# Layer-1 self-attention and feed-forward: value weights and small rows loaded in another place and order, last output product and feed-forward by row tile, rounding on VectorE and ScalarE

### What does this kernel compute?

```python
x = x + _L1_attn_ref(_layernorm(x), Wq, bq, Wk, bk, Wv, bv, Wo, bo, pk, pv)
x = x + _L1_ffn_ref(_layernorm(x), w1, b1, w2, b2)

def _L1_attn_ref(...):             # 16 heads of 32, 4 prefix keys
    q = x @ Wq + bq
    k = concat([x @ Wk + bk, pk]); v = concat([x @ Wv + bv, pv])
    scores = where(causal_mask, -inf, q @ k.T / HEAD_DIM ** 0.5)
    attn = softmax(only the 64 largest of each row of scores)
    return (attn @ v) @ Wo + bo

def _layer_norm(x):
    xc = x - mean(x); return xc * rsqrt(mean(xc * xc) + 1e-5)
def _activation_quant(x):
    scale = 127.0 / clip(max(abs(x), axis=-1), 1e-5)
    return clip(round(x * scale), -128, 127) / scale
def _weight_quant(w):
    scale = clip(mean(abs(w)), 1e-8)
    return clip(round(w / scale), -1, 1) * scale
def _bitlinear(x, w, b):
    return _activation_quant(_layer_norm(x)) @ _weight_quant(w).T + b
def _L1_ffn_ref(...):              # 512 -> 2048 -> 512
    return _bitlinear(gelu(_bitlinear(x, w1, b1)), w2, b2)
```

### What was edited?

- The value weights of self-attention (wv, 1 MB) get a place in the memory of cross-attention's split weights (w_hi, w_lo), which are done with once keys and values are made, and are fetched there, between the output weights of cross-attention and the feed-forward weights.
- In the self-attention stage the biases (rows) come first with a semaphore of their own, then cols, wq, the prefix values and keys, wk and wo. TensorE waits for rows and wv before the values, and for the other small transfers before the first scores. The transfers of b1 and b2 wait until both row tiles' values are made.
- The output product has no stage of its own. Half of row tile 0's product is put among the twelve steps, its other half and its bias at their end, and row tile 1's at the start of the feed-forward stage.
- The feed-forward goes through row tile 0, then row tile 1, as far as the transposed input. Gelu is issued for 512 columns at a time, and the statistics over the hidden row of one tile are taken between the scalings of the other.
- Rounding the hidden row: before, VectorE made three passes over 2048 columns; now VectorE makes two passes over each half, ScalarE a third that takes the rounding constant away again and writes bf16, and transposes, copies and the second product go by halves of 1024. The bias b2 is added to x ahead of the product.
- Each row tile of x is stored as soon as it is done, in the same stage.

```diff
-        self.w_hi, self.w_lo = t.sb("w_hi", [P, 2, CC, GW], F32R), t.sb("w_lo", [P, 2, CC, GW], F32R)
+        with ExitStack() as early:
+            t2 = Tiles(nc, early, "cross1")
+            self.w_hi, self.w_lo = t2.sb("w_hi", [P, 2, CC, GW], F32R), t2.sb("w_lo", [P, 2, CC, GW], F32R)
+        self.next_wv = t.sb("next_wv", [P, HC, HID])
...
+        self.wv_loaded = t.sem("wv_loaded")
...
-        self.w = {n: t.sb(n, [P, HC, HID]) for n in ("wq", "wk", "wv", "wo")}
+        self.w = {n: t.sb(n, [P, HC, HID]) for n in ("wq", "wk", "wo")}
...
     def load(self, sp, T):
-        for i, name in ((2, "wv"), (0, "wq"), (1, "wk"), (3, "wo")):
+        def load_weight(name):
             sp.dma_start(self.w[name][:], T[name + "_s1"].rearrange("(k p) n -> p k n", p=P))\
-              .then_inc(self.loaded[i], 16)
-        sp.dma_start(self.rows[:], T["rows_s1"]).then_inc(self.small_loaded, 16)
+              .then_inc(self.loaded[name], 16)
+
+        sp.dma_start(self.rows[:], T["rows_s1"]).then_inc(self.rows_loaded, 16)
         sp.dma_start(self.cols[:], T["cols_s1"]).then_inc(self.small_loaded, 16)
+        load_weight("wq")
         sp.dma_start(self.pv[:], T["pv"]).then_inc(self.small_loaded, 16)
         sp.dma_start(self.kT[:, :, S:SK], T["pkT"]).then_inc(self.small_loaded, 16)
-
-
-def self_attention_1(nc, T, c, fw, weights, rows_ready):
+        load_weight("wk")
+        load_weight("wo")
...
@@ -2220,6 +2190,7 @@
             @block.sync
             def _(sp):
                 weights.load(sp, T)
+                sp.wait_ge(v_done, QT)
                 fw.load_rows(sp, T)
...
                 def values(q):
                     for k in range(HC):
-                        nc.tensor.matmul(o_ps[:, q, :], xnT[:, k, q * P:(q + 1) * P], w["wv"][:, k, :],
+                        nc.tensor.matmul(o_ps[:, q, :], xnT[:, k, q * P:(q + 1) * P], wv[:, k, :],
                                          start=(k == 0), stop=False)
                     nc.tensor.matmul(o_ps[:, q, :], c["ones"][0:1, :], rows[:, 0, :],
...
                 ahead.turn(nc, pe, 0)
                 pe.wait_ge(ahead.copied, 1)
-                pe.wait_ge(loaded[2], 16)
-                pe.wait_ge(small_loaded, 64)
+                pe.wait_ge(wv_loaded, 16)
+                pe.wait_ge(weights.rows_loaded, 16)
                 values(0)
...
                 pe.wait_ge(masks_made, 1)
+                pe.wait_ge(small_loaded, 48)
                 score(0)
...
+                def rows_of_tile0(half):
+                    pe.wait_ge(stored, half + 1)
+                    for k in (2 * half, 2 * half + 1):
+                        nc.tensor.matmul(o_ps[:, 0, :], attnT[:, k, 0:P], w["wo"][:, k, :], start=(k == 0), stop=False)
+
                 for s in range(NS):
                     if s + 1 < NS:
                         score(s + 1)
+                    if s == len(SLOTS) + 1:
+                        pe.wait_ge(loaded["wo"], 16)
+                        rows_of_tile0(0)
                     turn(s)
                     output(s)
+                rows_of_tile0(1)
+                nc.tensor.matmul(o_ps[:, 0, :], c["ones"][0:1, :], rows[:, 1, :], start=False, stop=True)
...
-                act.wait_ge(small_loaded, 64)
+                act.wait_ge(small_loaded, 48)
...
-        output_projection(nc, c, "out4", attnT, HC, w["wo"], [(loaded[3], 16)], rows[:, 1, :])
-
-
-def feed_forward_1(nc, c, fw):
-
-
-
+        feed_forward_1(nc, c, fw, out, o_ps, attnT, w["wo"], rows[:, 1, :])
...
+def feed_forward_1(nc, c, fw, out, rows_ps, attnT, wo, bo):
+
+
+
+    HALF = INNER // 2
...
+        @block.sync
+        def _(sp):
+            rows_of_out = out.rearrange("a (t p) n -> p (a t) n", p=P)
+            for q in range(QT):
+                sp.wait_ge(x_done, q + 1)
+                sp.dma_start(rows_of_out[:, q, :], x[:, q, :]).then_inc(stored, 16)
+            sp.wait_ge(stored, 16 * QT)
+
+        @block.gpsimd
+        def _(pool):
+            nc.gpsimd.memset(back[:], -ROUND).then_inc(back_made, 1)
 
         @block.scalar
         def _(act):
             def token_rstd(n):
-                q = slice(n % QT, n % QT + 1)
+                q = slice(n // 2 % QT, n // 2 % QT + 1) if n < 2 * QT else slice(n % QT, n % QT + 1)
                 act.wait_ge(moments_done, n + 1)
-                nc.scalar.activation(logvar[:, q], mv[:, n % QT, 1:2], ACT.Ln, bias=c["eps5"][:]).then_inc(log_done, 1)
+                nc.scalar.activation(logvar[:, q], mv[:, q, 1], ACT.Ln, bias=c["eps5"][:]).then_inc(log_done, 1)
                 act.wait_ge(log_done, n + 1)
                 nc.scalar.activation(rstd[:, q], logvar[:, q], ACT.Exp, scale=-0.5).then_inc(rstd_done, 1)
 
-            def copy_turned(target, n, chunks):
-                act.wait_ge(a_turned, n + 1)
-                nc.scalar.activation(target, turned[:, 0:chunks, :], ACT.Copy).then_inc(a_copied, 1)
-
-            for n in range(2 * QT):
-                token_rstd(n)
             for q in range(QT):
-                copy_turned(aT1[:, :, q * P:(q + 1) * P], q, HC)
+                token_rstd(2 * q)
+                token_rstd(2 * q + 1)
+                act.wait_ge(in_turned, q + 1)
+                nc.scalar.activation(aT1[:, :, q * P:(q + 1) * P], turned[:, q, 0:HC, :], ACT.Copy).then_inc(in_copied, 1)
             for q in range(QT):
-                act.wait_ge(h_ready, 4 * q + 4)
-                nc.scalar.activation(h[:, q, :], h[:, q, :], ACT.Gelu).then_inc(gelu_done, 1)
+                for n in range(4):
+                    cols = slice(n * CH, (n + 1) * CH)
+                    act.wait_ge(h_ready, 4 * q + n + 1)
+                    nc.scalar.activation(h[:, q, cols], h[:, q, cols], ACT.Gelu).then_inc(gelu_done, 1)
             nc.scalar.preload_act_table_set("natural_log_exp_and_others")
             for q in range(QT):
                 token_rstd(2 * QT + q)
+            act.wait_ge(back_made, 1)
             for q in range(QT):
-                copy_turned(aT2[:, :, q * P:(q + 1) * P], QT + q, NI)
+                for half in range(2):
+                    n, cols = 2 * q + half, slice(half * HALF, (half + 1) * HALF)
+                    act.wait_ge(rounded, n + 1)
+                    at_least(act, h_turned, n - 1)
+                    nc.scalar.activation(hq[:, cols], h[:, q, cols], ACT.Identity, bias=back[:]).then_inc(h_quantised, 1)
+                for half in range(2):
+                    n = 2 * q + half
+                    act.wait_ge(h_turned, n + 1)
+                    nc.scalar.activation(aT2[:, 8 * half:8 * half + 8, q * P:(q + 1) * P], turned[:, half],
+                                         ACT.Copy).then_inc(h_copied, 1)
 
         @block.tensor
         def _(pe):
+            for k in range(HC):
+                nc.tensor.matmul(rows_ps[:, 1, :], attnT[:, k, P:S], wo[:, k, :], start=(k == 0), stop=False)
+            nc.tensor.matmul(rows_ps[:, 1, :], c["ones"][0:1, :], bo, start=False, stop=True).then_inc(rows_done, 1)
             for q in range(QT):
-                pe.wait_ge(a_ready, q + 1)
-                at_least(pe, a_copied, q)
+                pe.wait_ge(in_ready, q + 1)
                 for k in range(HC):
-                    last = nc.tensor.transpose(turned[:, k, :], hq[:, k * P:(k + 1) * P], fw.identb[:])
-                last.then_inc(a_turned, 1)
-            for q in range(QT):
-                pe.wait_ge(a_copied, q + 1)
+                    last = nc.tensor.transpose(turned[:, q, k, :], inq[:, q, k * P:(k + 1) * P], fw.identb[:])
+                last.then_inc(in_turned, 1)
+                pe.wait_ge(in_copied, q + 1)
                 for n in range(4):
                     at_least(pe, h_ready, 4 * (q - 1) + n + 1)
                     for k in range(HC):
                         last = nc.tensor.matmul(y_ps[:, n, :], aT1[:, k, q * P:(q + 1) * P],
                                                 w1q[:, k, n * CH:(n + 1) * CH], start=(k == 0), stop=(k == HC - 1))
                     last.then_inc(y1_done, 1)
+            pe.wait_ge(h_ready, 8)
             for q in range(QT):
-                pe.wait_ge(a_ready, QT + q + 1)
-                pe.wait_ge(a_copied, QT + q)
-                for k in range(NI):
-                    last = nc.tensor.transpose(turned[:, k, :], hq[:, k * P:(k + 1) * P], fw.identb[:])
-                last.then_inc(a_turned, 1)
-            for q in range(QT):
-                pe.wait_ge(a_copied, QT + q + 1)
-                pe.wait_ge(h_ready, 8)
-                for k in range(NI):
-                    last = nc.tensor.matmul(y_ps[:, q, :], aT2[:, k, q * P:(q + 1) * P], w2q[:, k, :],
-                                            start=(k == 0), stop=(k == NI - 1))
+                for half in range(2):
+                    n = 2 * q + half
+                    pe.wait_ge(h_quantised, n + 1)
+                    at_least(pe, h_copied, n - 1)
+                    for k in range(8):
```

(160 more changed lines are left out.)

2 lines of the change are left out of this document (removed).

### What does the profiler show before the change?

The page is one execution under the profiler, slowest core; times in us unless marked ns, Lnnn a source line. Parts: engine busy times, 40 slices in busy tenths (PEclk is TensorE's granted clock), DMA queues, the critical chain, the costliest instruction groups (busy, mean ns, idle before and its releaser), DMA issues. The chain is left out here.

```text
span 1893.6 us, 32311 instructions
## 1 busy us (share of the span) xinstructions
PE 1705.6 (90%) x10530; PEld 1325.3 (70%) x10530; DVE 1094.4 (58%) x2631; ACT 1117.2 (59%) x2315; POOL 285.6 (15%) x206
## 2 busy tenths in 40 slices
PE   7689999999999999999999999879999999865554
PEld 6478888888888888888874846467777777443222
DVE  3455565566555556655641521567777767338966
ACT  5467777777777777777760411146666666327622
POOL 2000000000000000000000000035555555402900
PEclk9799999999999999999999999989999999875557
DMA  7000000000000000000026033132222222530000
GB/s 270 13 6 4 7 6 3 6 6 6 3 6 3 6 6 6 3 6 3 4 92 233 1 129 127 34 78 67 73 68 74 67 67 68 215 114 1 2 1 11
DMA packets 53762, 89.41 MB, mean 47 GB/s; under 512 B 9489, under 2 KB 19225, under 8 KB 52514
## 3 DMA queue, kind: packets, MB, share of 16 engines
q1 hardware_dynamic: 53090, 87.65, 15.0%
q10 hardware_dynamic: 576, 0.52, 0.1%
HBM read 60.88 MB, written 0.52 MB: 32 GB/s over the span
## 5 line engine op out<-in xcount | busy, mean ns | idle before, releaser
L437 PE MATMUL cross_pc_ps<-layer_ctx_hl,cross_pt_hi 128*128 128x512 f32 x1024 | 371.3, 402 | 1.9 <-DVE cross_pt_lo L589 1.8
L589 DVE TENSOR_TENSOR cross_pt_lo<-cross_t_ps,cross_pt_hi 128x512 fp32r<-128x512 f32 x256 | 165.6, 686 | 333.2 <-ACT cross_pt_hi L532 333.2
L439 PE MATMUL cross_pc_ps<-layer_ctx_hl,cross_pt_lo 128*128 128x256 f32 x1024 | 287.0, 280 | 0.0
L437 PEld LDWEIGHTS cross_pc_ps<-layer_ctx_hl,cross_pt_hi 128*128 128x128 f32 x1024 | 192.4, 188 | 47.8 <-ACT cross_pt_hi L532 2.5
L1960 DVE TENSOR_REDUCE cross_chunk_max<-cross_ps 128x1 f32<-128x512 f32 (+1 forms) x256 | 172.0, 685 | 86.5 <-PE cross_ps L1560 84.5
L439 PEld LDWEIGHTS cross_pc_ps<-layer_ctx_hl,cross_pt_lo 128*128 128x128 f32 x1024 | 193.3, 189 | 3.7
L1711 ACT ACTIVATE cross_probs<-cross_ps 128x512 f32<-128x512 f32 x256 | 145.4, 595 | 83.1 <-PE cross_ps L1590 75.9
L520 ACT ACTIVATE cross_probs<-cross_probs,cross_negmax 128x512 f32<-128x512 f32 x256 | 183.7, 732 | 2.3 <-DVE cross_negmax L611 2.3
L499 ACT ACTIVATE cross_sq_hi<-cross_k_ps 128x512 fp32r<-128x512 f32 x128 | 76.5, 598 | 170.5 <-PE cross_k_ps L396 170.5
L600 DVE CUSTOM_DVE_ANT_0 cross_probs<-cross_s_ps,cross_rrms 128x512 f32<-128x512 f32 x256 | 165.9, 684 | 17.0 <-PE cross_s_ps L417 9.1
L1416 POOL TENSOR_TENSOR cross_halves<-cross_probs 128x512 f32<-128x512 f32 x120 | 152.5, 1297 | 12.7 <-ACT cross_probs L1711 12.7
(11 more groups left out here) (393 smaller groups left out, 3596.8 us busy)
## 6 DMA issues: line engine op xcount, KB each, us to landing
cross_stacks<-cross_k_hi SPq DMA_DIRECT2D x256, 64.0 KB, 2.0
cross_stacks<-cross_k_lo SPq DMA_DIRECT2D x128, 64.0 KB, 2.0
queries_wq<-in_wq SPq DMA_DIRECT2D x4, 1024.0 KB, 8.9
queries_raw<-in_ctxT SPq DMA_DIRECT2D x4, 1024.0 KB, 8.0
queries_raw<-in_ctx SPq DMA_DIRECT2D x4, 1024.0 KB, 5.7
layer_rows_w<-in_wo SPq DMA_DIRECT2D x4, 1024.0 KB, 8.1
layer_wide_w<-in_wq_s SPq DMA_DIRECT2D x4, 1024.0 KB, 13.3
layer_rows_w<-in_wo_s SPq DMA_DIRECT2D x1, 4096.0 KB
```

The source lines that it names most:

```text
L437: nc.tensor.matmul(pc_ps[:, q, :], pt_hi[:, q, cols], ctx_hl[:, tile, :], start=(tile == 0), stop=False)
L439: last = nc.tensor.matmul(pc_ps[:, q, 0:CD], pt_lo[:, q, cols], ctx_hl[:, tile, 0:CD], start=False, stop=(tile == NT - 1))
L589: nc.vector.tensor_tensor(pt_lo[:, q, :], t_ps[:, q, :], pt_hi[:, q, :].bitcast(F32), ALU.subtract).then_inc(ptlo_done, 1)
```

### How long did it take before?

| what | value |
|---|---|
| time, median of 3 (lowest to highest) | 1895.77 us (1895.36 to 1899.71) |
| the profiled execution: its time | 1895.31 us |
| the profiled execution: its span | 1893.6 us |
| TensorE matmul busy | 1705.6 us (90%) |
| VectorE busy | 1094.4 us (58%) |
| ScalarE busy | 1117.2 us (59%) |
| GpSimd busy | 285.6 us (15%) |
| mean granted TensorE clock | 0.934 |
| stage of self-attention begins, ends | about 1655, 1821 us into the span |
| output product, feed-forward, store | 1822 to 1835, 1835 to 1890, 1890 to 1893.6 us |

### What happened to the run time?

Faster: a run takes 1.5% less time than it did.

The changed kernel took 1868.84 us (median of 4, 1867.08 to 1870.26) against 1896.52 us for the kernel before (4 runs, 1895.36 to 1899.71): ratio 0.9852, 95% interval 0.984 to 0.9864. It is faster by about 27.7 us. The span of the profiled execution went from 1893.6 to 1866.3 us.

What follows compares the result with a forecast made beforehand. The prediction took chains of waits, with no engine full, to bound the last 240 us; 10.5 + 7 + 6 = 23.5 us saved gave 1872 us, range 1865 to 1880, chance of faster 0.96.

Steps and rivals of the forecast that it cites:

- Term 1: Start of self-attention: biases first and wv landed early let the values start at about 1659.6; about 10.5 us saved.
- Term 2: Output product to second norm of the hidden row: half of tile 0 done among the search steps; 7 us gained.
- The cost that the forecast named: Feed-forward: the two tiles' chains of norm and quantisation, about 7.7 us each, no longer share their waits for ScalarE.
- Term 3: Second half of the feed-forward: shorter VectorE rounding, second product for tile 1 alone, store without stage end; about 6 us.
- The forecast's own items: Rounding 1.2 us less per tile, tile 1's 0.8 us wait gone, last product 4 to 6 us instead of 7.55.
- the charge of 2 us: Rounding of the hidden row: ScalarE's pass and its copy by halves were to add about 2 us.
- The way to the other side: Late wq, wk and prefix keys keep the first 10.5 us, serial tile chains eat 13: about 1896 us; 0.03 within 0.3%, 0.01 slower.

### Why was the prediction right, and where its terms were off?

The forecast was 1872 us (1865 to 1880) from 1896: faster by 23.5 us, in three terms. The kernel took 1868.8 us, ratio 0.9852 (0.984 to 0.9864). The direction, the range and the cause of the first term held; the other two terms were too small, and in the last of them working by halves was charged as a cost, where the runs show it to be a gain.

**Main cause.** The work did not shrink; the last 240 us of this kernel are chains of waits, and the change took waits out of them at five places that add up to 27.1 us in the traces. The largest is the start of self-attention. TensorE stood idle for 11.02 us before the values, until the last of four small transfers landed behind 4 MB of weights; after the change it stood for 0.69 us, and the 166.1 us from the stage's first addition to the last attention copy became 155.8. The new loads alone in the kernel before gave 10.3 us by the trace and a ratio of 0.9949 (0.993 to 0.9968), the other stretches unchanged.

**Term 1, the loads, forecast 10.5 us: 10.3.** Right, and the search steps kept their length as said (134.5 us from the first search to the last attention copy in both). What the forecast did not ask is which half of the edit does it. With the order and the separate semaphore alone (and b1 and b2 fetched after the values, as in each of these kernels) the values started 8.75 us earlier, and the kernel was 5 us faster (ratio 0.9973, 0.9964 to 0.9983); with wv fetched ahead alone TensorE still waited 7.67 us for the last small transfer, and the kernel was 2.5 us faster (0.9987, 0.9976 to 0.9999). So the shared semaphore behind the weights was the greater part, and the place in given-up memory takes away what is then left, the landing of wv itself. By the Trainium skill, "DMA: Bandwidth & Descriptors", section "Queues, rings and completion order", descriptors are consumed in ring order on each DMA engine; the trace agrees, as with wv gone from the front the last transfer, behind 3 MB instead of 4, let the values start 3.36 us earlier.

**Term 2, output product and first half of the feed-forward, forecast 7 us: 8.7.** The first addition to x was put at 1827.5 us on the scale of the kernel before and came at 1827.8 (1817.34, moved back by 10.4). The step that failed is the length of the chain from there to the normalisation of the hidden row, forecast at 28.0 us and measured at 26.0. Its first part, a chain of norm and quantisation of about 7.7 us for each tile, was priced right: 7.5 and 7.7. What was left, 12.6 us by the forecast, took 10.8. The forecast does not list what it summed there, so where its 1.8 us went stays open; the trace shows one thing that makes this part shorter than its instructions. VectorE's passes of 512 columns, which alternate between the two tiles, cost the chain 0.65 us (scaling) and 0.60 us (statistics) each, less than the 0.73 and 0.68 us that they last:

```profile
1836.83 0.68 DVE L2606 BATCH_NORM_STATS2 ffn_stats<-ffn_h 128x6 f32<-128x512 f32 x1
1837.43 0.73 DVE L2644 SCALAR_TENSOR_TENSOR ffn_h<-ffn_y_ps,ffn_scale,ffn1w_b 128x512 f32<-128x512 f32 x1
1838.09 0.68 DVE L2606 BATCH_NORM_STATS2 ffn_stats<-ffn_h 128x6 f32<-128x512 f32 x1
```

The 16 such passes fill 10.1 us, where their durations add up to 11.3. The cost that the forecast named did come: with each tile waiting alone for ScalarE's scale factors, the way from the first statistics to the transposes of tile 1 grew from 12.2 to 14.5 us, with 0.7 us of tile 1's addition in it. But tile 0's first product now ran under tile 1's norms, and the way from these transposes to the normalisation of the hidden row fell from 15.3 to 10.8 us, so that both together went from 27.4 to 25.3. That reading is from the two traces; no run separates the tile order of this half from Gelu by 512 columns. With the output product put back as a stage of its own, the kernel lost 6.2 us by the trace (ratio 0.9898 where the change has 0.9852).

**Term 3, rounding, second product and store, forecast 6 us: 8.2.** Between the normalisation of the hidden row and the last addition 7.1 us went, and behind it 1.0 us. The forecast's own items give 2.75 to 4.75 us ahead of the store, which it did not price: 3.2 on VectorE, 1.55 to 3.55 for the last product, less 2 for ScalarE's pass and the copy by halves. VectorE's rounding of both tiles fell by 2.9 us (16.8 to 13.9), near the forecast. The step that failed is the charge of 2 us. ScalarE's pass costs 1.6 us in the tail, but working by halves is not a cost there: with three passes on VectorE over whole rows the stretch is 2.4 us longer than with the same passes over halves, since with whole rows the last product waits for 16 transposes and a copy of 1.88 us. Pass and halves together left the way from the last rounding pass to the last product 0.4 us longer than before (2.15 against 1.73). Two smaller misses: the last scaling and addition took 0.8 us instead of 1.5, as b2 had been added ahead, which the forecast left out; and the second product of tile 1, forecast at 4 to 6 us, took 3.63 at a granted clock of 1.00, the 2.4 GHz level, where the products of both tiles had taken 7.55.

In the kernel before, the 16 transposes ahead of the last products ran at 0.50 (1.2 GHz) after 6.87 us of idle; in the changed kernel TensorE had the 16 matmuls of tile 0 to do until 1857.1 us and went on with tile 1's transposes at the full clock. These rows of the changed kernel show it (from:to, length, busy us of PE, PEld, DVE, ACT, POOL with instructions, granted clock, DMA share, GB/s):

```profile
1852.50:1857.10 4.60, 4.60 (x18) 1.70 (x16) 4.43 (x8) 2.17 (x2) 0.00 (x0) 0.78 0.00 0
1857.10:1859.40 2.30, 1.24 (x17) 0.90 (x16) 2.07 (x3) 2.08 (x3) 0.00 (x0) 1.00 0.00 0
1859.40:1863.10 3.70, 3.63 (x16) 1.49 (x16) 0.00 (x1) 0.89 (x1) 0.00 (x0) 1.00 0.19 71
```

and these the kernel before, from its last transposes on:

```profile
1879.30:1881.10 1.80, 1.73 (x17) 1.73 (x18) 0.01 (x1) 0.00 (x0) 0.00 (x0) 0.50 0.00 0
1881.10:1884.90 3.80, 3.80 (x18) 1.68 (x16) 0.00 (x0) 1.88 (x1) 0.00 (x0) 0.88 0.00 0
```

In the kernels that keep the change's tile order, this last product took 3.62 or 3.63 us at 1.00 in all four traces. In the four that keep the old feed-forward, the last transposes ran at 0.50 and the products of both tiles took 7.55 us for 32 matmuls, or 7.1, 8.7 and 8.8 for 31; so what the tail saves depends by up to 1.7 us on the execution that it is compared with.

The rounding on two engines is the small part of this term. With all three passes back on VectorE the stretch grew by 1.26 us, and the time could not be told from the change's (ratio 0.9857, 0.9838 to 0.9875). ScalarE needs 1.15 us for a pass over half a row where VectorE needs 0.69, and it stands in the tail, so 1.6 of the 2.9 us that VectorE saves are given back. By the Trainium skill, "ScalarE: Activation LUTs", section "What ACT_TABLE_LOAD costs", an activation whose bias is a pointer takes about 280 ns + 0.833 ns for each column, by which an estimate for 1024 columns is 1.13 us; the trace, with 1.15 us, agrees. The halves are worth 2.4 us more (whole rows on VectorE against halves on VectorE), and the last 3.45 us belong to what the kernel without either keeps: tile 0's second product out of the end, b2 added ahead, no wait of tile 1 for tile 0's transposes, and the higher clock. No run separates these.

**The way to the other side**, that wq, wk and the prefix keys would land late and the serial tile chains eat the rest, did not come: in the changed kernel the first projection followed the copy of tile 1 after 0.69 us. The tile chains did become longer, by 2.4 us up to the transposes of tile 1, and the products that run under them gave 4.5 us back.

### What carries over to other kernels?

Look at what shares a semaphore and what lies ahead of it in the queue: a few small transfers behind megabytes of weights held the stage for 10 us, and moving either the order or the weight alone gave 5 and 2.5 us where both gave 9.7. Where a chain sets the end, cut it by tile so that one tile's product runs under the next tile's vector work; here TensorE also came to its last product at a granted clock of 1.00, where before it came from 6.87 us of idle to the last transposes at 0.50. Moving a pass to a slower engine pays only as far as it does not stand in the tail.

### What did the runs show of the hardware?

- An earlier start is not an equally earlier end. With the order of the transfers alone the values began 8.75 us earlier, but TensorE's granted clock stayed at 0.50 for 5.7 us (4.1 us at 0.52 in the kernel before and in the changed one, which then ran at 1.00), rose to 0.97 and fell to 0.55 again for 3.8 us while it was busy, and 2.7 of the 8.75 us were lost by the first search. Its ten executions, 5 us faster in the median, fit that, but whether the second fall belongs to this timing or is chance was not settled.
- VectorE passes that do not wait for one another cost a chain less than their own length: 0.60 and 0.65 us for passes that last 0.68 and 0.73 us. Where a pass waits for the one before, nothing overlaps: a rounding pass of 0.75 us started at 1847.47, the next at 1848.26.
- The same code ahead of self-attention took up to 4.7 us more or less from one execution to another, with a granted clock between 0.93 and 0.95 in its first 300 us. An effect of 1 to 2 us is read from a stretch of the trace, not from the whole time.
